# A second mixture moved into the last steps of the attention loop: sorted units for thirteen groups, all experts for the last three

## The chip, the cores and the metric

The kernel runs on one core of one Trainium2 chip. The metric is device microseconds of one execution; lower is better. Times of the trace are microseconds from the start of the profiled span. The engines are TensorE (PE, its weight loads PEld), VectorE (DVE), ScalarE (ACT), GpSimd (POOL) and SyncE (SP, which issues transfers); a q behind a name (SPq, PEq) is the engine's sequencer.

## The reference, cut to what matters

`x` and a context of 64 x 64 tokens of 128 numbers go through two layers, each an attention and a mixture of experts, with gated residuals. The part at stake is the last one: a routed linear layer over eight experts, of which each token takes the best.

```python
x = x + tanh(g_xattn[0]) * attention_0(layernorm(x), ctx, ctx)          # 16 heads, causal by chunks of 32
x = x + tanh(g_ffn[0])   * mixture_0(layernorm(x))                      # top 2 of 8, gated, hidden 256
x = x + tanh(g_xattn[1]) * attention_1(ctx, layernorm(x), mask)         # 16 heads of 64
x = x + tanh(g_ffn[1])   * mixture_1(layernorm(x))
def mixture_1(x):                                                       # x: [64, 64, 128]
    probs = softmax(x @ router_w.T + router_b)                          # 8 experts
    top1, weights = argmax(probs), max(probs)
    return (x @ expert_w[top1].T + expert_b[top1]) * weights            # per token, 128 x 128 each
```

All is fp32.

## The kernel before

The 4096 tokens are 32 tiles of 128 rows (`NT`), two tiles a group (`GT`), 16 groups (`NG`). Every engine has its own program, written out by hand in order; they meet at semaphores, and an instruction that waits holds up all that is behind it on its engine. Blocks (`nc.Block()`) follow one another: `setup`, `attention0`, `mixture0`, `attention1_main`, `mixture1`; a block ends when every engine has reached its end.

`attention1_main` goes through steps g from -2 to 18, each of eight slots u (`each_group`). Several groups are under way at once. In step g, group g has its softmax, group g + 1 its projections; the output products of group g - 1 end in slots 0 to 4, are turned in slot 6, and the residual is added. Group g - 2 is normalised (POOL, slots 0 to 3; ACT, slot 4), turned (slot 5) and routed (slot 7). For group g - 3, DVE finds expert, weight and place in fourteen small instructions (`route_steps`), and POOL writes its rows in slot 5 by an indirect transfer to an expert's part of a table in HBM (`sort.dram`, L1559): 258 numbers a row, the normalised row, the residual row, the weight and the token's number. So steps 16 to 18 hold ever less attention: in step 16 the last output products, in 17 the last normalisation, in 18 the last routing.

`mixture1` is a block by itself. DVE makes a table from the counts (L1640 to L1657, seventeen instructions, each waiting for the one before): which 128 rows and which expert each of 39 units has (`UNITS` = 32 + 7). Per unit SP reads the row offset into a register (L1602) and loads the rows (L1603), up to four ahead; TensorE turns them (L1611); ACT copies the turned rows (L1631); TensorE multiplies a row of ones with the expert's bias (L1622, fp32) and the turned rows with the expert's matrix (L1623, fp32); DVE weighs and adds the residual (L1665); POOL scatters the rows to the output (L1677). Rows that belong to no token get a number past the end, and the scatter's bound drops them.

Of the kernel before, what the change touches and what calls it, by code (L numbers as in the profile page):

```python
# [4 lines left out]
F32 = mybir.dt.float32  # L5
# [21 lines left out]
UNITS = NT + E - 1  # L27
PITCH = CAP + P
FAR = float(1 << 20)
ROUTE1 = 14  # L30
AHEAD = 4
# [328 lines left out]
def setup(nc, v, io):  # L360

    with ExitStack() as ctx:
# [5 lines left out]
        with nc.Block() as block:  # L368

            @block.sync  # L370
            def _(sp):

                first = slice(0, FIRST_GROUPS * GT)
                for tile, tokens in ((v.xa, io["x"]), (v.cx, io["ctx_1024"])):
                    sp.dma_start(tile[:, first], tokens[:, first]).then_inc(v.first_loaded, 16)

            @block.scalar
            def _(act):
                for name, tile in (("L0_xattn_Wq", v.wq0), ("L0_xattn_Wk", v.wk0), ("L0_xattn_Wv", v.wv0), ("L0_xattn_Wo", v.wo0)):
                    act.dma_start(tile[:], io[name]).then_inc(v.weights0_loaded, 16)  # L380
                for name, col in (("L0_xattn_bq", 0), ("L0_xattn_bk", 1), ("L0_xattn_bv", 2)):
                    act.dma_start(v.vec0[:, col:col + 1], io[name].rearrange("(d a) -> d a", a=1)).then_inc(v.weights0_loaded, 16)
                act.dma_start(v.bo_row[:], io["L0_xattn_bo"].rearrange("(a d) -> a d", a=1).broadcast_to([3, D])).then_inc(v.weights0_loaded, 16)
                for name, col in (("g_xattn", 0), ("g_ffn", 2)):
                    act.dma_start(v.gate[:, col:col + 2], io[name].rearrange("(a d) -> a d", a=1).broadcast_to([P, 2])).then_inc(v.weights0_loaded, 16)

            @block.gpsimd
            def _(pool):
# [14 lines left out]
                nc.gpsimd.memset(v.sort.one_row[:], 1.0)  # L403
# [30 lines left out]
def attention0(nc, v, io):  # L434
# [9 lines left out]
    with ExitStack() as ctx:  # L444
# [44 lines left out]
        with nc.Block() as block:  # L489

            @block.sync
            def _(sp):
# [22 lines left out]
                sp.dma_start(v.sort.b_row[:], io["L1_ffn_expert_b"].rearrange("(a e) d -> a (e d)", a=1)).then_inc(v.sort.bias_loaded, 16)  # L515
# [124 lines left out]
            def _(act):  # L640
# [50 lines left out]

                act.wait_ge(v.first_loaded, 32)

                def weights():

                    act.wait_ge(v.weights0_loaded, 160)
                    nc.scalar.activation(v.tgate[:], v.gate[:], ACT.Tanh).then_inc(v.gates_ready, 1)
                    act.wait_ge(weights_ready, 2)
# [181 lines left out]
def mixture0(nc, v):  # L880
# [5 lines left out]
    with ExitStack() as ctx:  # L886
# [18 lines left out]
        product_done, high_done, low_done = sem("product_done"), sem("high_done"), sem("low_done")  # L905

# [17 lines left out]
        with nc.Block() as block:  # L924
# [142 lines left out]
            def _(dve):  # L1067
                def step(u, inside):
# [9 lines left out]
                    if inside(u) and u - FIRST_STATS in range(NT):  # L1078
                        nc.vector.bn_stats(v.ctx_stat6[:, u - FIRST_STATS, :], v.cx[:, u - FIRST_STATS, :])
                    if u - COMBINE_AT in range(3) and inside(u):  # L1080
# [13 lines left out]
                FIRST_STATS, COMBINE_AT = 4, FIRST_UNIT[1] + 8  # L1094
# [47 lines left out]
def attention1_main(nc, v, w, sort):  # L1142
# [7 lines left out]
    with ExitStack() as ctx:  # L1150
# [20 lines left out]

        ps_s = [pb(f"c_ps_s{i}", [P, 4, KEYS]) for i in range(2)]
# [13 lines left out]
        token_ready = sem("token_ready")  # L1186
        banks_opened, masked = sem("banks_opened"), sem("masked")

        with nc.Block() as block:
# [20 lines left out]

            @block.tensor
            def _(pe):
                def step(g, par, pairs):
                    for u in range(U):
# [28 lines left out]
                        if u == 0 and there(g + 1):  # L1243
# [3 lines left out]
                            if there(g - 3):  # L1247
                                pe.wait_ge(route, ROUTE1 * (g - 3) + 1)
# [4 lines left out]
                        if u == 2 and there(g - 3):  # L1253
                            pe.wait_ge(route, ROUTE1 * (g - 3) + 6)
# [9 lines left out]
                        if u == 3 and there(g + 1):  # L1264
                            pe.wait_ge(kv_t_ready, 2 * (g + 1) + 2)
                            pe.wait_ge(lat_low, g + 2)
                            if there(g - 3):
                                pe.wait_ge(route, ROUTE1 * (g - 3) + 9)
# [3 lines left out]
                        if u == 5 and there(g - 2):  # L1272
# [3 lines left out]
                            if there(g - 3):  # L1276
                                pe.wait_ge(route, ROUTE1 * (g - 3) + 9)
# [29 lines left out]
                        if there(gq):  # L1307
# [8 lines left out]
                            last.then_inc(q_done, 1)  # L1316

# [4 lines left out]
                each_group(pe, step)  # L1322

            @block.scalar
            def _(act):
                def seed_mask(g, u):

                    nc.scalar.activation(ps_s[u % 2][:], w.keep[:, GB * g + u % GB, :].unsqueeze(1).broadcast_to([P, 4, KEYS]),  # L1328
                                         ACT.Identity, bias=w.minus_huge[:, 0:1], scale=3e38).then_inc(masked, 1)

# [4 lines left out]
                def step(g, par, pairs):  # L1335
                    for u in range(U):
# [41 lines left out]
                        if u == 1 and there(g - 3):  # L1378
                            act.wait_ge(route, ROUTE1 * (g - 3) + 3)
                            nc.scalar.activation(exps[:], shifted[:], ACT.Exp).then_inc(exps_ready, 1)  # L1380
                        if u == 4 and there(g - 2):
                            act.wait_ge(v.normed3, g - 1)
                            if there(g - 4):
# [434 lines left out]
```

## Time and profile before

| | us |
|---|---|
| median of 3 runs (lowest, highest) | 1048.99 (1044.96, 1049.54) |
| the profiled execution | 1048.28 |
| its span, first to last instruction | 1046.6 |
| busy in the span: PE, DVE, ACT, POOL | 918.6, 716.0, 720.8, 580.2 |
| mean granted clock of TensorE | 0.925 |

The execution is 1.7 us longer than its span. Busy time is counted by instruction; a stretch's length less an engine's busy time is that engine's idle time. A granted clock of 1.0 is 2.4 GHz, 0.5 is 1.2 GHz.

### The profile page before, as it was taken

Reading aid. Unit: us, or ns where it says so; the run is one execution under the profiler, and the core shown is the slowest. Engines: PE = TensorE matmul, PEld = TensorE weight load, DVE = VectorE, ACT = ScalarE, POOL = GpSimd, SP = SyncE. Lnnn points to the kernel's source line nnn. Section 1 sums busy time; section 2 is a strip of 40 time slices with the busy share of each in tenths; the row PEclk is TensorE's granted clock in tenths of the full one; section 3 lists DMA queues with packets and bytes.
Section 4 is the critical chain, followed back from the end, with each engine's and each line's share of the span. In section 5 each row is a group of like instructions: output and inputs, shape, how many; then the busy total and the mean of one; then the engine's idle time right before and its main releaser. Section 6 shows DMA issues by size and latency. Waiting matters only on the chain. (4 is left out here: it accounts for less than half of the span.)

```text
span 1046.6 us, 20736 instructions
## 1 busy us (share of the span) xinstructions
PE 918.6 (88%) x6149; PEld 809.0 (77%) x6149; DVE 716.0 (68%) x1893; ACT 720.8 (69%) x2133; POOL 580.2 (55%) x1066
## 2 busy tenths in 40 slices
PE   1899998994599999699999999999999999970897
PEld 1687877883498898689899899899899899860564
DVE  3887779761656564688788888888888888753222
ACT  2688777773256565488988989988989988850111
POOL 5456556577574010755667666767666554442454
PEclk9999999997699999899999999999999999995555
DMA  8900000000474553000000000000000000000332
GB/s 333 350 2 2 1 1 1 6 21 24 153 243 161 186 188 132 24 8 12 9 9 22 20 19 22 19 9 22 20 20 20 12 1 12 11 22 21 101 114 66
DMA packets 43589, 63.19 MB, mean 60 GB/s; under 512 B 8383, under 2 KB 32580, under 8 KB 42841
## 3 DMA queue, kind: packets, MB, share of 16 engines
q1 hardware_dynamic: 35298, 46.87, 13.2%
q0 software_dynamic: 6880, 14.73, 4.4%
q8 instruction: 53, 0.87, 0.4%
q14 instruction: 56, 0.45, 0.1%
q10 hardware_dynamic: 1302, 0.27, 0.1%
HBM read 26.15 MB, written 24.09 MB: 48 GB/s over the span
## 5 line engine op out<-in xcount | busy, mean ns | idle before, releaser
L1554 POOL TENSOR_TENSOR turned_w<-turned_w,c_recip 128x512 f32<-128x512 f32 x128 | 133.1, 1040 | 151.1 <-DVE c_recip L1414 142.3
L1366 ACT ACTIVATE turned_w<-c_ps_s,c_neg_max 128x128 f32<-128x128 f32 x512 | 181.4, 380 | 5.9 <-DVE c_neg_max L1419 5.4
L1225 PE MATMUL c_ps_s<-c_kv_t,c_q_t 128*128 128x128 f32 x1024 | 140.3, 280 | 9.2 <-ACT c_ps_s L1328 8.5
L1225 PEld LDWEIGHTS c_ps_s<-c_kv_t,c_q_t 128*128 128x128 f32 x1024 | 124.2, 191 | 19.2 <-issue 16.5
L1347 ACT ACTIVATE c_y_h<-c_ps_y 128x512 fp32r<-128x512 f32 x128 | 76.4, 597 | 53.8 <-PE c_ps_y L61 53.7
L1366 ACT ACTIVATION_READ_ACCUMULATOR turned_w<-c_ps_s,c_neg_max 128x1 f32 x512 | 113.0, 221 | 0.0
L1424 DVE TENSOR_TENSOR c_y_l<-c_ps_y,c_y_h 128x512 fp32r<-128x512 f32 x128 | 87.9, 687 | 36.2 <-ACT c_y_h L1347 35.9
L1433 DVE COPY c_q_t<-c_ps_q 128x512 f32<-128x512 f32 x128 | 87.8, 686 | 13.8 <-PE c_ps_q L61 13.6
L1328 ACT ACTIVATE c_ps_s<-c_keep,c_minus_huge 128x512 f32<-128x512 uint8 x128 | 89.2, 698 | 2.9 <-PE c_ps_s L1319 2.9
L840 POOL TENSOR_TENSOR a_normed<-a_probs,a_recip 128x768 f32<-128x768 f32 x32 | 47.4, 1480 | 75.4 <-DVE a_recip L742 75.3
L1429 DVE TENSOR_TENSOR c_probs_l<-c_ps_t,c_probs_h 128x512 fp32r<-128x512 f32 x128 | 87.1, 680 | 0.0
L1419 DVE TENSOR_REDUCE c_neg_max<-c_ps_s 128x4 f32<-128x512 f32 x128 | 85.6, 669 | 0.3 <-PE c_ps_s L1225 0.3
L61 PE MATMUL c_ps_o<-c_y_h,n_h 128*128 128x256 f32 x256 | 82.7, 323 | 0.7 <-DVE c_y_l L1424 0.7
L61 PE MATMUL c_ps_q<-c_lat_h,m_h 128*128 128x256 f32 x256 | 75.3, 294 | 2.9 <-DVE c_lat_l L1438 2.9
L285 POOL DMA_INDIRECT moe_rows<-moe_dram,place x64 | 65.6, 1026 | 21.2 <-DMA moe_dram<-b_made 9.3
L1241 PEld LDWEIGHTS c_ps_t<-ident,turned_w 128*128 128x128 f32 x512 | 63.7, 141 | 17.1
L1241 PE MATMUL c_ps_t<-ident,turned_w 128*128 128x128 f32 x512 | 76.6, 272 | 0.0
L276 POOL DMA_INDIRECT sorted_rows<-xa,place x64 | 62.6, 978 | 25.2 <-issue 18.5
L1354 ACT ACTIVATE c_probs_h<-c_ps_t 128x512 fp32r<-128x512 f32 x128 | 76.3, 596 | 0.1
L61 PE MATMUL c_ps_q<-c_lat_l,m_h 128*128 128x256 f32 x256 | 72.5, 283 | 0.0
L61 PE MATMUL c_ps_q<-c_lat_h,m_l 128*128 128x256 f32 x256 | 72.5, 283 | 0.0
L61 PE MATMUL c_ps_o<-c_y_l,n_h 128*128 128x256 f32 x256 | 71.9, 281 | 0.0
(330 smaller groups left out, 2684.8 us busy)
## 6 DMA issues: line engine op xcount, KB each, us to landing
b_own_up<-up_w SPq DMA_DIRECT2D x46, 256.0 KB, 2.4
b_staged<-sorted_rows SPq DMA_DIRECT2D x46, 128.0 KB, 2.4
moe_dram<-b_made SPq DMA_DIRECT2D x46, 128.0 KB, 2.1
d_staged<-sorted_rows SPq DMA_DIRECT2D x39, 129.0 KB, 2.1
sorted_rows<-zero_rows SPq DMA_DIRECT2D x1, 3456.0 KB, 21.6
sorted_rows<-zero_rows SPq DMA_DIRECT2D x1, 2432.0 KB, 13.3
up_w<-in_L_ffn_w_up SPq DMA_DIRECT2D x1, 2048.0 KB, 13.7
xa<-in_x SPq DMA_DIRECT2D x1, 1536.0 KB, 7.0
```

The source lines that it names most:

```text
L61: last = nc.tensor.matmul(out, a, b, start=start and i == 0, stop=stop and i == 2)
L1225: last = nc.tensor.matmul(bank[:, i], q_t[:, b, h:h + 2].rearrange("p h s -> p (h s)"), kv_t[par ^ flip][:, b], start=False, stop=i == 3, ...
L1241: last = nc.tensor.transpose(ps_t[:, i * P:(i + 1) * P], normed[u % 2][:, i], v.ident[:])
L1328: nc.scalar.activation(ps_s[u % 2][:], w.keep[:, GB * g + u % GB, :].unsqueeze(1).broadcast_to([P, 4, KEYS]), ACT.Identity, bias=w.minus_h ...
L1347: nc.scalar.activation(y_h[:, HH * half:HH * (half + 1), b * SEQ:(b + 1) * SEQ], ps_y[:].rearrange("p (h s) -> p h s", h=HH), ACT.Copy).th ...
L1354: nc.scalar.activation(probs_h[:], ps_t[:], ACT.Copy).then_inc(probs_high, 1)
L1366: last = nc.scalar.activation(probs[us % 2][:, i], ps_s[us % 2][:, i], ACT.Exp, bias=neg_max[us % 2][:, i:i + 1], accum_out=sums[us % 2][: ...
L1419: nc.vector.tensor_reduce(neg_max[us % 2][:], ps_s[us % 2][:], AX.X, ALU.max, negate=True).then_inc(max_ready, 1)
L1424: nc.vector.tensor_tensor(y_l[:, HH * half:HH * (half + 1), b * SEQ:(b + 1) * SEQ], ps_y[:].rearrange("p (h s) -> p h s", h=HH), y_h[:, HH ...
L1429: nc.vector.tensor_tensor(probs_l[:], ps_t[:], probs_h[:].bitcast(F32), ALU.subtract).then_inc(probs_low, 1)
L1433: nc.vector.tensor_copy(q_t[:, :, 2 * pair:2 * pair + 2].rearrange("p b h s -> p h b s"), ps_q[pair % 2][:].rearrange("p h (b s) -> p h b ...
L1554: nc.gpsimd.tensor_tensor(normed[u1 % 2], probs[u1 % 2], recip[u1 % 2][:].unsqueeze(2).broadcast_to([P, 4, KEYS]), ALU.mult).then_inc(norm ...
```

## The change

- `mixture1` is gone as a block. Its units run inside `attention1_main`: unit k in slot k of steps 16 to 18 (24 slots), the others behind the loop (`each_slot_left`). On each engine `unit(k)` stands at the end of a slot.
- Only the first 13 groups are sorted (`SPARSE`): 26 tiles, 33 units. The table's seventeen instructions stand in DVE's slots 3 to 7 of step 15 (`table_step`).
- The last 3 groups multiply each tile with all eight experts (`dense_products`: two banks of 512 columns, in slot 7 of step r + 2 and slot 1 of step r + 3 for the two tiles of group r). ACT scales each expert's part by the token's weight or zero (`part_dense`), DVE sums the eight and adds them to the residual (`add_dense`), and SP stores the tile. They are not scattered to the table and need fewer routing instructions (`dense_steps`).
- The bias is one bf16 product of three rows, the bias split in high, middle and low parts. DVE splits it in seven steps during seven late units of `mixture0` (`split_bias`).
- The output scatter has no bound. Rows of no token go to the rows of the last four tiles (`SCRAP`), which SP stores once the scatters have landed.
- Row offsets and expert columns are read into registers eight at a time. Units are loaded each to a place of its own, in tensors no longer in use; the result overwrites the residual in place.
- The first bias and gate loads are issued by SP, not ACT, and the gate's tanh stands ahead of ACT's first wait.

```diff
+AHEAD = 4
+SPARSE = 13
+SPARSE_TILES = GT * SPARSE
+UNITS = SPARSE_TILES + E - 1
+SCRAP = BATCH * SEQ - AHEAD * P
+LOADS = 4
+BATCH_OF_VALUES = 8
...
+            SLOTS_LEFT, ONE_BANK = 3 * U, 6
+            def unit_bank(m):
+                return ps_o[:, 0:D] if m > ONE_BANK and m % 2 else ps_q[1][:, 0, 0:D]
+            def each_slot_left(unit):
+                for k in range(SLOTS_LEFT, UNITS + 1):
+                    unit(k)
+            @block.sync
+            def _(sp):
+                sp.wait_ge(table, 13)
+                for i in range(2):
+                    sp.wait_ge(sort.scattered[i], 16 * GT * len(range(i, SPARSE, 2)))
+                for k in range(UNITS):
+                    if k % BATCH_OF_VALUES == 0:
+                        _, rows_at = nc.values_load_multi_w_load_instructions(offset_row[0:1, k:min(k + BATCH_OF_VALUES, UNITS)],
...
+                    if k >= LOADS:
+                        sp.wait_ge(unit_turned, k - LOADS + 1)
+                    sp.dma_start(unit_rows[k], sort.dram[bass.ds(rows_at[k % BATCH_OF_VALUES], P), :]).then_inc(unit_loaded[k % LOADS], 16)
+                for n in range(SPARSE_TILES, NT):
+                    sp.wait_ge(dense_added, n - SPARSE_TILES + 1)
+                    i = n - (NT - AHEAD)
+                    if i >= 0:
+                        sp.wait_ge(sort.stored[i], 16 * len(range(i, UNITS, AHEAD)))
+                    sp.dma_start(rows_out[n * P:(n + 1) * P, :], v.xb[:, n, :]).then_inc(v.dense_stored, 16)
...
             @block.tensor
+                def unit(k):
+                    if k == 0:
+                        pe.wait_ge(table, 15)
+                        pe.wait_ge(q_ready, 8 * NG)
...
+                    if k < UNITS:
+                        pe.wait_ge(unit_loaded[k % LOADS], 16 * (k // LOADS + 1))
+                        if k:
+                            pe.wait_ge(unit_copied, k)
+                        nc.tensor.transpose(ps_q[0][:, 0, 0:P], unit_rows[k][:, 0:D], v.ident[:]).then_inc(unit_turned, 1)
+                    if k >= 1:
+                        m = k - 1
+                        pe.wait_ge(unit_copied, m + 1)
+                        if m == ONE_BANK + 1:
+                            pe.wait_ge(out_copied, NG)
+                        elif m:
+                            pe.wait_ge(unit_done, m if m <= ONE_BANK else m - 1)
+                        col = cols.pop(m)
+                        nc.tensor.matmul(unit_bank(m), v.ones_row[:], sort.b_three[:, bass.ds(col, D)], start=True, stop=False)
+                        nc.tensor.matmul(unit_bank(m), unit_hat_t[m % 2][:], sort.e_t[:, bass.ds(col, D)], start=False, stop=True
+                                         ).then_inc(expert_done, 1)
+                def dense_products(r, t):
...
+                    for half, bank in enumerate(dense_banks[t]):
+                        wide_cols = slice(half * 4 * D, (half + 1) * 4 * D)
+                        nc.tensor.matmul(bank, v.ones_row[:], sort.b_three[:, wide_cols], start=True, stop=False)
+                        last = nc.tensor.matmul(bank, hat3_t[:, t * P:(t + 1) * P], sort.e_t[:, wide_cols], start=False, stop=True)
+                    last.then_inc(dense_done, 1)
...
+                        if u == 7 and dense(g - 2):
+                            dense_products(g - 2, 0)
+                        if u == 1 and dense(g - 3):
+                            dense_products(g - 3, 1)
+                        if g >= NG:
+                            unit(U * (g - NG) + u)
...
             @block.scalar
+                def unit(k):
+                    if k < UNITS:
+                        act.wait_ge(unit_turned, k + 1)
+                        if k >= 2:
+                            act.wait_ge(expert_done, k - 1)
+                        nc.scalar.activation(unit_hat_t[k % 2][:], ps_q[0][:, 0, 0:P], ACT.Copy).then_inc(unit_copied, 1)
+                def part_dense(r, t, half):
...
+                    for e in range(4 * half, 4 * half + 4):
+                        last = nc.scalar.activation(parted[t][:, e], dense_banks[t][half][:, (e % 4) * D:(e % 4 + 1) * D], ACT.Copy,
+                                                    scale=dense_w[:, t, e:e + 1])
+                    last.then_inc(dense_parted, 1)
...
             @block.vector
+                def unit(k):
+                    if k >= 1:
+                        m = k - 1
...
+                        nc.vector.tensor_scalar(targets[:, m:m + 1], unit_rows[m][:, 2 * D + 1:2 * D + 2], outside[:, m:m + 1], None, ALU.max)
+                        dve.wait_ge(expert_done, m + 1)
+                        nc.vector.scalar_tensor_tensor(unit_rows[m][:, D:2 * D], unit_bank(m), unit_rows[m][:, 2 * D:2 * D + 1],
+                                                       unit_rows[m][:, D:2 * D], ALU.mult, ALU.add).then_inc(unit_done, 1)
+                def add_dense(r, t):
...
+                    nc.vector.reduce_sum(dense_sum[:], parted[t].rearrange("p e d -> p d e"), AX.X).then_inc(dense_summed, 1)
+                    dve.wait_ge(dense_summed, n + 1)
+                    nc.vector.tensor_tensor(v.xb[:, tile, :], dense_sum[:], v.xb[:, tile, :], ALU.add).then_inc(dense_added, 1)
...
             @block.gpsimd
+                def unit(k):
+                    if k >= 1:
+                        m = k - 1
+                        pool.wait_ge(unit_done, m + 1)
+                        if m >= AHEAD:
+                            pool.wait_ge(sort.stored[m % AHEAD], 16 * (m // AHEAD))
+                        nc.gpsimd.indirect_dma_start(out=rows_out, out_offset=bass.IndirectOffsetOnAxis(ap=targets[:, m:m + 1], axis=0),
+                                                     in_=unit_rows[m][:, D:2 * D], in_offset=None).then_inc(sort.stored[m % AHEAD], 16)
...
-        mixture1(nc, v, w, out)
```

## Rows read from the trace of the kernel before

**Rows 1.** Busy time by stretch: stretch, length, then each engine.

```profile
core 0: us, PE busy (x) PEld busy (x) DVE busy (x) ACT busy (x) POOL busy (x), PEclk, DMA share, GB/s
390.00:900.00 510.00, 495.09 (x3694) 452.30 (x3693) 407.24 (x1031) 435.78 (x1497) 305.69 (x614) 0.99 0.07 22
...
916.00:932.00 16.00, 12.96 (x88) 10.84 (x87) 9.34 (x23) 12.33 (x41) 6.34 (x7) 1.00 0.05 18
932.40:940.80 8.40, 6.26 (x45) 5.30 (x45) 4.40 (x21) 2.66 (x7) 4.95 (x15) 1.00 0.06 19
940.80:947.30 6.50, 1.97 (x11) 1.38 (x10) 2.48 (x14) 1.78 (x5) 4.68 (x14) 0.70 0.11 41
...
942.00:944.00 2.00, 0.26 (x4) 0.17 (x4) 1.54 (x9) 0.18 (x1) 1.47 (x6) 0.87 0.00 0
980.00:1010.00 30.00, 29.78 (x87) 19.93 (x87) 8.36 (x36) 4.90 (x18) 16.95 (x18) 0.50 0.38 110
```

**Rows 2.** The chain that ended last: start, us, what.

```profile
971.49 0.72 PE d_ps_y L1622 x2
972.21 0.72 PE d_ps_y L1623 x2
972.93 0.21 PE d_ps_x L1611
...
1040.64 0.98 POOL out_tokens L1677
```

**Rows 3.** Timeline about the seam: start, us, engine, instruction, idle before.

```profile
932.41 0.50 PE L61 MATMUL c_ps_y<-c_probs_h,c_kv_h 128*128 128x512 f32 x1 [0.42 <-DVE c_probs_l L1429]
...
950.97 0.96 POOL L1559 DMA_INDIRECT sorted_rows<-d_rows,d_place  x1 [0.28 <-POOL d_rows L1546]
952.24 0.96 POOL L1559 DMA_INDIRECT sorted_rows<-d_rows,d_place  x1 [0.30 <-issue]
960.98 0.10 POOL L1670 MEMSET d_nothing<- 128x8 f32 x1 [7.78 <-POOLq L1189]
...
967.24 0.24 DVE L1657 TENSOR_SCALAR d_outside<-d_again,d_lane 128x39 f32<-128x39 f32 x1
...
970.02 0.45 PE L1611 MATMUL d_ps_x<-ident,d_staged 128*128 128x128 f32 x1 [21.14 <-DMA d_staged<-sorted_rows]
```

**Rows 4.** Groups by line from 970 on; the scatter's landing.

```profile
L1677 POOL DMA_INDIRECT out_tokens<-d_done,d_targets x39 | 38.4, 983 | 41.6 <-DVE d_done L1665 26.3 <-issue 15.4
...
L1665 DVE SCALAR_TENSOR_TENSOR d_done<-d_ps_y,d_staged 128x128 f32<-128x128 f32 x39 | 13.7, 351 | 51.2 <-PE d_ps_y L1623 51.2
L1631 ACT ACTIVATE d_hat_t<-d_ps_x 128x128 f32<-128x128 f32 x39 | 10.8, 277 | 77.9 <-PE d_ps_x L1611 77.9
...
DMA to landing us min/median/max: 2.1/2.4/4.2
```

**Rows 5.** SP's reads of a row offset: ns min/median/max, first and last start.

```profile
L1602 SPq TENSOR_LOAD <-d_offset_row x39: 262/267/308, 967.0 to 1032.9; - x39
L1602 SPq FUSED_REGOPS  x39: 152/152/164, 967.3 to 1033.2; - x39
```

**Rows 6.** Timeline of a late unit of the first mixture.

```profile
378.13 1.03 PE L972 MATMUL b_ps_g<-b_xn,b_own_up 128*128 128x256 f32 x4
...
379.00 1.05 PE L992 MATMUL b_ps_d<-down_w,b_hidden 128*128 x8
...
379.83 0.69 DVE L1071 SCALAR_TENSOR_TENSOR b_gated<-b_tanh,b_ps_g 128x512 f32<-128x512 f32 x1 [0.76 <-ACT b_tanh L1040]
...
382.67 0.69 DVE L1071 SCALAR_TENSOR_TENSOR b_gated<-b_tanh,b_ps_g 128x512 f32<-128x512 f32 x1 [0.76 <-ACT b_tanh L1040]
```

**Rows 7.** A group of the second attention, whole span: busy us, mean ns, idle before.

```profile
L1366 ACT ACTIVATE turned_w<-c_ps_s,c_neg_max 128x128 f32<-128x128 f32 x512 | 181.4, 380 | 5.9 <-DVE c_neg_max L1419 5.4
```

**Rows 8.** Timeline: TensorE's first work.

```profile
17.78 0.66 PE L613 MATMUL a_ps_aux<-ident,a_x_hat 128*128 128x128 f32 x2 [17.78 <-DVE bk_four L823]
```

**Rows 9.** Timeline: a bf16 product of the routing.

```profile
935.69 0.18 PE L1258 MATMUL c_ps_x<-c_chosen,before 128*128 128x16 bf16 x1
```

More of the change, by code:

```diff
@@ L1252, in step @@
                             last.then_inc(hat_turned, 1)
-                        if u == 2 and there(g - 3):
-                            pe.wait_ge(route, ROUTE1 * (g - 3) + 6)
+                        if u == 2 and there(g - 3) and not dense(g - 3):
+                            pe.wait_ge(route, route_base(g - 3) + 6)
                             if there(g + 1):
@@ L1382, in step @@
                             act.wait_ge(v.normed3, g - 1)
-                            if there(g - 4):
+                            if there(g - 4) and not dense(g - 4):
                                 act.wait_ge(sort.scattered[par], 32 * pairs - 32)
@@ L1386, in step @@
                                 at = GT * (g - 2) + t
-                                nc.scalar.activation(sort.rows[par][:, t, 0:D], v.xb[:, at, :], ACT.Identity, scale=v.rstd3[:, bass.ds(at, 1)],
+                                last = nc.scalar.activation(sort.rows[par][:, t, 0:D], v.xb[:, at, :], ACT.Identity, scale=v.rstd3[:, bass.ds(at, 1)],
                                                      bias=v.shift3[:, bass.ds(at, 1)])
-                            nc.scalar.activation(sort.rows[par][:, :, D:2 * D], v.xb[:, bass.ds(GT * (g - 2), GT), :], ACT.Copy).then_inc(hat3_ready, 1)
+                                if dense(g - 2) and t == GT - 1:
+                                    last.then_inc(hat3_ready, 1)
+                            if not dense(g - 2):
+                                nc.scalar.activation(sort.rows[par][:, :, D:2 * D], v.xb[:, bass.ds(GT * (g - 2), GT), :], ACT.Copy).then_inc(hat3_ready, 1)
                         if u == 5 and there(g - 2):
@@ L1397, in step @@
                             nc.scalar.activation(kv_h[1 - par][:], ps_x[:].rearrange("p (b d) -> p b d", b=GB), ACT.Copy).then_inc(kv_high, 1)
+                        if g >= NG:
+                            unit(U * (g - NG) + u)
+                        if dense(g - 3) and 2 <= u < 6:
+                            part_dense(g - 3, u // 2 - 1, u % 2)
                 each_group(act, step)
+                each_slot_left(unit)
             @block.vector
@@ L1462, in step @@
                             last.then_inc(x3_stats, 1)
+                        if dense(g - 3) and u in (4, 6):
+                            add_dense(g - 3, u // 2 - 2)
+                        if g >= NG:
+                            unit(U * (g - NG) + u)
                 def residual(g):
@@ L1478, in route_steps, with route_step1 @@
+                def route_step1(r, par, i, done):
                     wide, rows = [P, GT, E], sort.rows[1 - par]
-                    if i or there(r - 1):
-                        dve.wait_ge(route, ROUTE1 * r + i)
+                    if done:
+                        dve.wait_ge(route, done)
+                    if i in (14, 15):
+                        if dense(r - 1):
+                            dve.wait_ge(dense_parted, 4 * (r - SPARSE))
+                        last = nc.vector.tensor_scalar(dense_w[:, i - 14], chosen[:, i - 14], rows[:, i - 14, 2 * D:2 * D + 1], None, ALU.mult)
@@ L1542, in step @@
                                 v.norm3_part(pool, g - 2, i)
-                        if there(g - 3) and u == 5:
-                            pool.wait_ge(route, ROUTE1 * (g - 2))
+                        if there(g - 3) and not dense(g - 3) and u == 5:
+                            pool.wait_ge(route, route_base(g - 2))
                             nc.gpsimd.tensor_copy(sort.rows[1 - par][:, :, 2 * D + 1], sort.token[:, bass.ds(GT * (g - 3), GT)]).then_inc(token_ready, 1)
@@ L1555, in step @@
                                                     ).then_inc(normed_ready, 1)
-                        if there(g - 3) and u == 5:
+                        if there(g - 3) and not dense(g - 3) and u == 5:
                             for t in range(GT):
```

301 lines of the change are left out of this document (170 added, 131 removed).

## The prediction

> **What bounds the kernel now.** Read the engines by stretch first [rows 1]. From 390 to 900 us, the sixteen groups of the second attention, TensorE is busy 495 of 510 us at the full clock; the change leaves that loop's body as it is, so nothing is to be won there. The stretch that it rewrites begins at 932.4, where step 16 of the loop begins (the last group's last value product, [rows 3]), and ends with the span at 1046.6: 114.2 us. In it TensorE is busy 6.3 of 8.4 us to 940.8 and 2.0 of 6.5 us to 947.3, and its granted clock falls from 1.0 to 0.5 (2.4 to 1.2 GHz) in two microseconds of which it works 0.26. It stays at 0.5 for the rest, although from 980 to 1010 it counts as busy 29.8 of 30 us.
>
> The timeline of the seam comes next [rows 3]. POOL starts its last sorted scatter at 952.24; its next instruction, the first of the next block, starts at 960.98, and 7.8 us of that is idle. The table on DVE ends at 967.48 and the first unit is turned at 970.02. So 17 us pass with TensorE idle, one block end and one table long.
>
> Last, the chain that ended last [rows 2]. From 971 to 1039 it runs on TensorE: per unit 0.72 us of bias product, 0.72 of expert product, 0.21 of transpose when nothing is late (0.21 is the shortest that recurs; up to 0.48 when a load is late). The units hold 39 x 1.76 = 68.6 us of the span, at half clock, with TensorE as the bound. It ends on POOL: the last scatter starts at 1040.64, 0.98 long, and 5.0 us after its end the span is over.
>
> **What goes.** The block end (7.8), the table as an exposed stretch (961.7 to 970.0, 8.3 with the first load), six of 39 units (10.6), and of the other 33 the fp32 bias pair of 0.72, which becomes one bf16 product. No bf16 product of 128 columns stands in the trace; the nearest [rows 9], 16 columns wide, shows 0.18. I take 0.15; the bounds are 0.02 and 0.72. A unit then asks TensorE for 0.21 + 0.15 + 0.72 = 1.1 us at half clock, and about 0.5 at full.
>
> **What comes, step by step of the loop.**
>
> *Step 15.* The seventeen table instructions now stand between DVE's attention work. They took 5.8 us in a row; DVE is busy 9.3 of the 16 us from 916 to 932 [rows 1], so they fit, though some delay the next maximum or split. I take 1.0 us; bounds 0 (all in gaps) and 5.8 (none).
>
> *Step 16* is 8.4 us of TensorE's order today. Its order is fixed, so all that is inserted adds, unless it fills a wait. Two dense products: four 256-column fp32 instructions start 0.87 us before the next group does [rows 6], 0.217 each at full clock, so a 512-column product of two instructions is 0.87, its bf16 bias 0.22 by the same rate for one pass, and a tile of two banks 2.2: 4.4 for both. Eight units: five stand behind output products of the attention, which hide the copy, 0.5 each; three wait for their own chain, 0.85 each (0.35 on DVE [rows 4], 0.3 of product, 0.2 of handovers, an estimate): 5.1. Reading eight column numbers into registers: one read is 0.27 and each value's arithmetic 0.15 [rows 5], so 0.27 + 8 x 0.15 = 1.5, exposed once; the second batch falls where PE waits for ACT. Step 16: 8.4 + 4.4 + 5.1 + 1.5 = 19.4. The bounds of a batch are 0 (the queue ahead covers it) and 8 x 0.42 = 3.4, one read per value.
>
> The Trainium skill (Runtime: NRT & Kernel Launch, Instruction fetch mechanics) gives about 0.2 us per register for a register load even in bulk; by that an estimate for a batch is 8 x 0.2 + 8 x 0.15 = 2.8, and with five batches on TensorE the sum would be up to 6.5 us later, 1022. The one-value rows agree in size; no row here shows a batch.
>
> *Step 17*, which I put wholly at half clock. Units 8 x 1.1 = 8.8. Two dense tiles at twice 2.2: 8.8. In four slots ACT scales four 128 x 128 pieces of a dense bank; the nearest row is the exponential of the same shape from PSUM, 0.38 [rows 7], so a slot holds 4 x 0.38 + 0.28 = 1.8 on ACT against 1.1 on TensorE: 4 x 0.7 = 2.8. Normalising and turning the last group's rows and the router add 1.9 as they do today. Together 22.3. *Step 18*: 8.8 + 4.4 + 2.8 = 16.0.
>
> *The ten units left.* Here POOL ends last. A scatter is 0.98 with 0.3 to 0.7 of issue before it: two in a row without a bound on the rows start 1.27 apart (950.97 and 952.24, [rows 3]); with the bound, 15.4 us of issue in 23 cases [rows 4] is 0.67 each, so 1.65. I take 1.3, so 13.0; bounds 11 (TensorE's 1.1) and 16.5.
>
> *The end.* From unit to scatter 0.7 of issue, scatter 0.98, landing 2.4 [rows 4]. New behind it: the last four dense tiles share their rows with the scrap of the scatters, so SP stores them only after all have landed: 0.42 of SP's own as for a register and an issue today [rows 5], and 2.1, the shortest landing of a scatter [rows 4]. Closing as today, 1046.6 - 1041.6 - 2.4 = 2.5. Together 9.1.
>
> *At nothing.* The seven bias-splitting instructions on DVE in the first mixture are 3 rows of 1024, about 1.35 us each at the rate of the 512-wide instruction there [rows 6]; a unit there is 2.84 us long (379.83 to 382.67), DVE spends twice 0.69 on it and waits 0.76 for ACT before one of the two [rows 6], and the product that reads the result comes two units later. If that cover fails, 7 x 0.6 = 4 us. The first bias loads go to SP's queue instead of ACT's, ahead of the second part of x: TensorE's first work waits for DVE until 17.78 [rows 8], and DVE for normalised rows, not for weights; if it failed, some 2.5 us for six issues. POOL's constants in group 3 lie in its 204 idle us of the main loop [rows 1].
>
> **The sum.** 932.4 + 1.0 + 19.4 + 22.3 + 16.0 + 13.0 + 9.1 = 1013.2 of span. The profiled execution took 1048.28 for a span of 1046.6, 1.7 more (and 0.7 under the median of the runs): 1014.9, about 1015.
>
> **Rivals.**
>
> *The clock holds through steps 17 and 18.* At full clock the slots are bound by ACT (four at 1.8) and POOL (four at 1.3), the dense tiles are 2.2 and the rest 1.4: 18.2 and 14.6 instead of 22.3 and 16.0, the rest as before: 1009.4. For it: dense products come every few microseconds, and today's fall followed a stretch of 0.26 in 2 us. Against it: the units did not bring the clock back in 30 us of busy engine. The Trainium skill (TensorE: Matmul & The Clock Gate, Part 1) has half clock as the state after idling and full clock after sustained activity. By that rule dense products hold the clock, and the time is this rival's; the fall after idling agrees with it, the units at 0.5 do not.
>
> *POOL alone is the bound.* 33 x 1.28 + two normalisations of 3.0 (POOL's 4.95 of step 16 less two scatters of 0.98, [rows 1]) = 48.2 from 936, then 2.4 + 0.42 + 2.1 + 2.5: 991.6 of span, 993. For it: POOL has the longest instruction per unit. Against it: TensorE's fixed order has 20 us of waits and dense work in which no unit ends.
>
> *Half clock from step 16, and scatters still at 1.65.* Step 16's products double, 12 more, and the ten last units give 3.5 more: 1031. For it: the new waits thin TensorE's work at the start of step 16. Against it: the clock was 1.0 there with TensorE busy three quarters, and the change adds work.
>
> *Slower: loads one at a time.* If a slot had to hold its own load, 0.42 of register, 2.1 of landing and 1.1 of products, it would be 3.6 long, and 34 slots 122: 932.4 + 1 + 122 + 9.1 + 1.7 = 1066. It decides from 3.1 us a slot. For it: TensorE stands in order at each unit's load, with the attention's rest queued behind, ACT and DVE waiting for that. Against it: four loads are in flight, as today, when 39 units went through at 1.76.
>
> **Chances.** The forecast 0.52 (own range 1005 to 1025); full clock 0.17, POOL-bound 0.14, half clock and slow scatters 0.13, loads one at a time 0.04. Half a per cent, 5 us, is about what a measurement tells from no change. Faster by over 0.5%: 0.95; within: 0.02; slower: 0.03. The range leaves out the last rival and half of the edges: 993 to 1033.
>
> **What would show it.** Right: no block end before the span's last microseconds; table rows between 917 and 933; unit transposes from about 935; step 18 over near 991; one bf16 bias product under 0.2 us; scatters 1.3 us apart at the end; a granted clock of 0.5 from about 953. Wrong: a clock of 1.0 to 990; ACT or DVE, not TensorE, with the waits in steps 17 and 18; TensorE waiting for unit loads; the attention's last output product much later than 945.

## The result and the profile after

The changed kernel takes 1017.78 us (median of four runs, 1014.01 to 1020.53) against 1046.97 for the kernel before beside it: a ratio of 0.971, 95% interval 0.969 to 0.973. The forecast was 1015, with 993 to 1033 around it. The profiled execution took 1017.33 for a span of 1015.6, against 1013.2 in the sum.

Busy time by stretch, with the columns of [rows 1] (stretch, length, each engine, granted clock, DMA share, GB/s):

```profile
932.00:944.00 12.00, 11.40 (x55) 6.67 (x53) 4.94 (x22) 2.76 (x10) 2.86 (x9) 1.00 0.26 70
944.00:956.00 12.00, 10.26 (x34) 6.09 (x34) 7.05 (x16) 5.54 (x21) 5.73 (x9) 0.62 0.28 85
956.00:968.00 12.00, 8.97 (x34) 4.38 (x33) 6.07 (x24) 4.95 (x19) 7.44 (x16) 0.93 0.29 83
968.00:980.00 12.00, 12.00 (x30) 5.71 (x29) 5.57 (x21) 3.21 (x14) 4.48 (x6) 0.50 0.27 79
980.00:992.00 12.00, 10.24 (x27) 4.53 (x25) 4.89 (x14) 5.31 (x22) 4.04 (x5) 0.50 0.24 70
992.00:1004.00 12.00, 11.18 (x40) 6.96 (x39) 6.41 (x22) 2.77 (x11) 8.22 (x10) 0.50 0.52 143
```

The seam of [rows 3], with TensorE idle, is gone: it now works 8.97 to 12 of each 12 us. The granted clock falls in the second stretch, comes back to 1.0 at 957, in the third, and is 0.50 (1.2 GHz) from 968 to the end.

TensorE's timeline (start, us, instruction, idle before in brackets):

```profile
932.41 0.39 PE L1345 MATMUL c_ps_s<-d_b_three,ones_row 3*128 3x512 bf16 x1
932.73 1.13 PE L1346 MATMUL c_ps_s<-e_t,c_hat_t 128*128 128x512 f32 x2
...
934.66 0.80 PE L66 MATMUL c_ps_y<-c_probs_h,c_kv_h 128*128 128x512 f32 x1
...
947.00 0.45 PE L1322 MATMUL c_ps_q<-ident,cx 128*128 128x128 f32 x1 [1.74 <-issue]
...
952.77 2.08 PE L1346 MATMUL c_ps_s<-e_t,c_hat_t 128*128 128x512 f32 x2
...
957.87 0.30 PE L1322 MATMUL c_ps_q<-ident,cx 128*128 128x128 f32 x1
...
966.34 0.30 PE L1322 MATMUL c_ps_q<-ident,cx 128*128 128x128 f32 x1 [2.65 <-issue]
...
977.45 0.42 PE L1322 MATMUL c_ps_q<-ident,xa 128*128 128x128 f32 x1
...
989.11 0.45 PE L1322 MATMUL c_ps_q<-ident,xa 128*128 128x128 f32 x1 [1.76 <-issue]
```

A dense bank takes 0.32 + 1.06 at full clock and 0.53 + 2.01 at half. Three idle stretches stand before the transposes of units 4, 12 and 20, 6.1 us together; there the program reads eight expert columns into registers. Those reads have rows of their own (line, durations min/median/max in ns, first and last start); the third row is a price that the prediction did not have, DVE's sum over the eight experts of a dense tile:

```profile
L1315 PEldq FUSED_REGOPS  x33: 146/146/151, 934.0 to 998.7; - x33
...
L1315 PEldq TENSOR_LOAD <-d_expert_col x5: 305/592/644, 933.4 to 998.3; - x5
...
L1723 DVE TENSOR_REDUCE e_dense_sum<-c_q_t x6: 1874/1888/1900, 945.4 to 992.1; 128x128 f32<-128x1024 f32 x6
```

The chain that ended last, which answers to [rows 2], shows a unit at half clock (0.21, 0.21, 0.72: 1.15 instead of 1.76), two of the sums, and POOL at the end:

```profile
977.65 0.21 PE c_ps_q L1322
977.87 0.21 PE c_ps_o L1331
978.08 0.72 PE c_ps_o L1332 x2
...
988.56 1.90 DVE e_dense_sum L1723
...
992.14 1.91 DVE e_dense_sum L1723
...
1009.02 0.97 POOL out_tokens L1847
```

POOL's timeline over the last scatters:

```profile
991.43 0.97 POOL L1847 DMA_INDIRECT out_tokens<-xa,d_targets  x1 [2.21 <-DVE xa L1714]
...
995.02 0.97 POOL L1847 DMA_INDIRECT out_tokens<-xa,d_targets  x1 [1.34 <-DVE xa L1714]
996.29 0.97 POOL L1847 DMA_INDIRECT out_tokens<-xa,d_targets  x1 [0.30 <-issue]
...
1009.02 0.97 POOL L1847 DMA_INDIRECT out_tokens<-c_q_t,d_targets  x1 [0.31 <-DMA out_tokens<-c_q_t,d_targets]
```

From 995.02 the last twelve go out 1.27 apart. TensorE begins its last unit product at 1005.36, and POOL its last scatter 3.7 us later.

### The profile page after: what moved, and what is told of

Read it like the earlier page. It is cut to its first block, busy times and chain, and to the rows that moved or that the text cites. A ratio compares the mean times of both kernels' runs of the same rounds, so it can differ in the third digit from the quotient of the medians.

```text
span 1015.6 us, 20513 instructions
## 1 busy us (share of the span) xinstructions
PE 907.9 (89%) x6110; PEld 791.4 (78%) x6110; DVE 727.5 (72%) x1891; ACT 730.8 (72%) x2172; POOL 569.5 (56%) x1051
## 3 DMA queue, kind: packets, MB, share of 16 engines
q1 hardware_dynamic: 36028, 46.49, 13.3%
## 4 chain that ended last, share of the span: by engine, by line
PE 42%; ACT 10%; issue 3%; DVE 2%; POOL 1%; DMA 0%; ACTq 0%; POOLq 0%
PE c_ps_s L1361 11%; PE c_ps_y L66 8%; PE c_ps_o L66 7%; PE c_ps_q L66 6%; PE c_ps_t L1377 4%; ACT turned_w L1528 3%; ACT c_ps_s L1471 2%; ACT c_probs_h L1516 2%; ACT c_kv_t L1535 1%; ACT c_y_h L1509 1%; PE c_ps_s L1346 1%; POOL out_tokens L1847 1%; PE c_ps_q L1332 1%; PE c_ps_x L1406 1%; PE c_ps_x L1415 1%
## 5 line engine op out<-in xcount | busy, mean ns | idle before, releaser
L1605 DVE COPY c_q_t<-c_ps_q 128x512 f32<-128x512 f32 x128 | 87.7, 686 | 13.7 <-PE c_ps_q L66 13.4
L844 POOL TENSOR_TENSOR a_normed<-a_probs,a_recip 128x768 f32<-128x768 f32 x32 | 47.4, 1482 | 74.5 <-DVE a_recip L746 74.3
```

Of the source, the lines that this page charges most:

```text
L1605: nc.vector.tensor_copy(q_t[:, :, 2 * pair:2 * pair + 2].rearrange("p b h s -> p h b s"), ps_q[pair % 2][:].rearrange("p h (b s) -> p h b ...
```

## The experiments

Ratios are to the kernel before, run beside each. The profiles of kernels that do the same up to 930 us reach the second attention (the first product of its block) between 416.6 and 421.6, so a median carries, by my estimate from that spread, some 2 us that no edit made. "Tail" is what the edits can touch: in one profile, from the first dense product to the end of the span. Each tail is one execution's; that of `bound`, whose scatters show no cost of its edit, is 0.9 longer than the changed kernel's, so a difference of 1 us between two tails says nothing.

| kernel | median us | ratio (95%) | tail us |
|---|---|---|---|
| changed kernel | 1017.78 | 0.971 (0.969 to 0.973) | 1015.6 - 932.4 = 83.2 |
| before_bias | 1040.54 | 0.993 (0.990 to 0.996) | |
| before_bias8 | 1029.73 | 0.982 (0.980 to 0.983) | |
| units_behind | 1025.44 | 0.977 (0.975 to 0.980) | 1027.1 - 933.5 = 93.6 |
| bound | 1017.25 | 0.970 (0.968 to 0.973) | 1017.2 - 933.1 = 84.1 |
| ahead6 | 1013.21 | 0.967 (0.966 to 0.969) | 1011.5 - 929.1 = 82.4 |
| sums_late | 1015.46 | 0.968 (0.966 to 0.971) | 1015.5 - 934.4 = 81.1 |
| batch_moved | 1014.14 | 0.968 (0.966 to 0.970) | 1011.9 - 930.7 = 81.2 |
| dense_thin (leaves work out) | 1003.27 | 0.958 (0.956 to 0.960) | 999.0 - 929.1 = 69.9 |
| filler2 | 1009.08 | 0.963 (0.961 to 0.966) | 1008.8 - 933.0 = 75.8 |
| best_a | 1010.84 | 0.962 (0.960 to 0.965) | 1010.3 - 933.9 = 76.4 |
| best_b | 1011.31 | 0.962 (0.960 to 0.965) | 1010.0 - 930.8 = 79.2 |
| last_tile | 1004.72 | 0.960 (0.958 to 0.962) | 1003.0 - 928.7 = 74.3 |

**The bias alone, in the kernel before (before_bias).**

```
- nc.tensor.matmul(ps_y[u % 2][:, 0:D], w.one_row[:], w.b_row[:, bass.ds(col, D)], ...)
+ nc.tensor.matmul(ps_y[u % 2][:, 0:D], v.ones_row[:], w.b_three[:, bass.ds(col, D)], ...)
```

> The kernel before with one part of the change alone: the units' bias as a bf16 product of three rows, split on DVE in the first mixture; blocks, 39 units and the bound on the scatter's rows as before. Theory of the prediction: a unit asks TensorE for 0.21 + 0.21 + 0.72 = 1.15 us instead of 1.76, and POOL's scatter with its bound, 1.65, sets the pace: 39 x 0.11 = 4 us less, about 1044. Rival: the bound costs nothing, POOL could go at 1.27 and the units follow at 1.27 to 1.3: 39 x 0.47 = 18 less, about 1030. Second rival: the bias product is hidden anyway, 1048.

It took 1040.5, between the two, and by neither reason. Its scatters come mostly in threes, 1.28 apart with the bound still on them, and then a gap. The chain shows what the gap is: a load, the transpose, DVE, SP's register, and the next load.

```profile
1003.05 2.11 DMA d_staged<-sorted_rows
1005.21 0.47 PE d_ps_x L1635
1005.90 0.74 PE d_ps_y L1647 x2
1006.66 0.36 DVE d_done L1689
1007.04 0.35 SPq L1626
1007.83 2.20 DMA d_staged<-sorted_rows
```

The four tiles for loads are freed only when DVE has ended a unit; at 1.76 a unit that was enough (TensorE's waits for loads behind the first came to 1.0 us in the kernel before), at 1.15 it is not (11.1 us). Eight tiles (before_bias8: `LOADS = 8` for `AHEAD` in SP's loads and their readers) test that.

> The kernel before with the bf16 bias as in the earlier run and eight tiles for the units' loads instead of four. If the loads set the pace there (a load is asked for when DVE has ended the unit four before, and takes 2.1 us and more), the units now follow POOL at 1.27 to 1.3 instead of 1.49 on average: 39 x 0.2 = 8 us less than 1040.5, about 1032. If POOL's waits come from TensorE or DVE, no change: 1040.

It took 1029.7. In the waits of TensorE by what ended them (us in total, times, longest), the loads go from 15 waits to two, first in the bias kernel, then with eight tiles; about 21 us of each is the wait for the first load.

```profile
PE d_ps_x L1635 <- DMA d_staged<-sorted_rows: 32.1, 15, 21.0
```

```profile
PE d_ps_x L1636 <- DMA d_staged<-sorted_rows: 21.7, 2, 21.1
```

So the old order of blocks already gives 19 of the 30 us (1.85 of 2.9% by the ratios), once the bias is short and the loads are deep enough. The change has both: each unit has a tile of its own, and a load waits only for the transpose four units back.

**The units behind the loop (units_behind).** `SLOTS_LEFT = 0`, and no unit in the steps.

> The changed kernel with all 33 units behind the loop instead of in its last three steps. Theory of the prediction's terms: the steps without units take 32 to 37 us (8.4, the dense tiles 2.65 or 4.9 each, ACT's parts, the router), then POOL's 33 x 1.27 = 42 run alone: 935 + 35 + 2 + 42 + 6.6 + 1.7 = 1022, so the interleaving gives 4 us. Rival: the units were hidden in waits of the attention and the dense tiles, and all 33 are exposed, 1035. Second rival: POOL's rate alone counts and it starts 35 us later: 1040.

1025.4, 3 above the expected. The first unit ends on DVE at 972.7, 39 us after the first dense product; ahead of it stands one of DVE's sums over the experts (1.9), which the expected time did not have. The last scatter starts 48 after that, 1.5 a unit, with three of the register reads in it again. Running units in the last steps is worth 7 us by the ratios, 10.4 by the tails. Between this kernel and before_bias8 lie 4 us by the ratios, in which the block end, the exposed table, six units fewer and the dense products stand together; no run takes them apart.

**The bound back on the scatters (bound).** `bounds_check=BATCH * SEQ - 1, oob_is_err=False`.

> The changed kernel with the bound on the rows of the output's scatters back. If the bound costs POOL 0.38 per scatter (1.65 against 1.27), the last twelve scatters, which run one behind the other, cost 12 x 0.38 = 4.5 more: about 1022, and they start 1.65 apart. If the 1.65 of before was the wait for TensorE's units and not the bound, no more than 1 us: 1018, still 1.27 apart.

```profile
1009.33 0.98 POOL L1847 DMA_INDIRECT out_tokens<-c_q_t,d_targets  x1 [0.30 <-issue]
1010.61 0.98 POOL L1847 DMA_INDIRECT out_tokens<-c_q_t,d_targets  x1 [0.31 <-DMA out_tokens<-c_q_t,d_targets]
```

1.28 apart with it, 1.27 without: it costs 0.01 a scatter, and nothing in the time. The 0.67 of issue of [rows 4] was not the bound's price.

**Six lanes of scatters (ahead6).** `AHEAD = 6`. A lane is one of the semaphores that scatters take in turn; with four, a scatter waits until the one four before it has landed.

> The changed kernel with six lanes of scatters instead of four, all six dense tiles as scrap. If POOL's own rate of 1.27 a scatter sets its last run, nothing changes: 1018. If the waits for landings that the chain shows there (lanes released three times) hold POOL, two more lanes free it: 1014 to 1016. The stores of all six tiles then stand behind the landings: up to 0.7 more.

The median is 4.6 lower, but in the profiles the second attention began 3.1 earlier (416.55 against 419.63); the tail is 0.8 shorter, which by `bound` says nothing. The last scatters are still 1.27 apart, now with no landing named before any of them: POOL's own rate sets them, and the landings in the chain came just in time.

**The last sums late (sums_late).** The two `add_dense` of group 15 behind the last unit.

> The changed kernel with the sums of the last dense group (two reductions of 1.9 us and two additions on DVE) moved behind the last unit. Theory: POOL's two waits of 2.2 and 1.3 us for DVE, before its last run of scatters, go, and the last scatter starts 3.5 us sooner: 1014; the sums then run while the last scatters go out and cost nothing. Rival: POOL only waits elsewhere, since TensorE gives a unit every 1.15 us and had itself waited only 0.8 us for DVE: 1017. Second rival: the stores of the last tiles become late: 1019.

The tail is 2.1 shorter, but 0.7 of it stands before the edit: from the first dense product to the transpose of unit 20 it takes 56.0 us here and 56.7 in the changed kernel. POOL's wait of 1.34 goes, the one of 2.2 stays (1.95): it was less the sum that held the unit there than the third read of columns on TensorE (1.76 idle before unit 20). So of the 3.5 us that the theory gave the sums, some 1.3 are theirs alone. In best_a below, with both moved, POOL waits 0.47 there.

**The reads of columns moved (batch_moved).**

```
- if k < UNITS and (k == 0 or k % BATCH_OF_VALUES == BATCH_OF_VALUES // 2):
+ BATCHES = {0: (0, 8), 7: (8, 16), 15: (16, 24), 17: (24, UNITS)}
+ if k in BATCHES:
```

> The changed kernel with the reads of the expert columns moved: behind the dense products in slots 7, 15 and 17 of the units instead of slots 4, 12, 20 and 28. Theory 1: TensorE's idle 6.1 us before the transposes of units 4, 12 and 20 is the reads alone, and the two falls of the granted clock (at 947 and 968) follow these idle stretches: the idle goes, the clock stays at 1.0 through the dense tile at 952, units reach POOL 6 to 9 us sooner, and the end comes 4 to 8 us sooner, 1010 to 1014. Theory 2: the clock falls at about the same places whatever the reads do; 6 us less on TensorE, of which POOL's queue of scatters at the end gives back a part: 1013 to 1016. Theory 3: POOL's rate alone sets the end: 1018.

Theory 2: the tail is 2.0 shorter, and the clock falls as before (0.72 in 944 to 956, 0.50 from 968). The idle put down to issue is gone, but other waits stand where it stood; the longest of TensorE's waits are now:

```profile
PE c_ps_x L1414 <- ACT d_rows L1548: 3.1, 2, 2.0
PE c_ps_q L1321 <- ACT d_hat_t L1479: 1.4, 2, 1.1
```

ACT's `d_rows` is the last group's normalised rows, which wait for POOL; and POOL normalises between scatters, a few instructions at a time. TensorE's waits from 930 on still come to 7.1 us, against 7.9 (6.1 of them before the reads) in the changed kernel: most of that idle stood over such waits. And since TensorE still idled ahead of both falls, up to 1.98 us at 964.65, the run does not say whether idle makes the clock fall.

**Dense products of 8 columns for 512 (dense_thin).**

> The changed kernel with 8 of each 512 columns of the dense products: the mixture of the last three groups is left out, waits and order stay. Theory of the prediction: the six dense tiles hold TensorE for 22.9 us (2.75 + 2.65 + 4.9 + 2.65 + 5.0 + 4.95); without them POOL's 33 scatters at 1.27 and two normalisations set the end, 940 + 42 + 6 + 6.6: about 994 to 998. Rival: the dense tiles run in TensorE's waits and cost little: 1012 to 1018. Second rival: without the dense products the clock falls earlier, and half of the gain is lost: 1003 to 1008.

The tail is 13.3 shorter, not 20. The stretches 932 to 944, 944 to 956 and 956 to 968 show why:

```profile
932.00:944.00 12.00, 9.27 (x53) 7.57 (x53) 5.78 (x21) 5.72 (x22) 4.78 (x8) 0.86 0.27 71
944.00:956.00 12.00, 9.36 (x44) 6.42 (x42) 8.03 (x31) 5.21 (x21) 7.63 (x15) 0.71 0.43 117
956.00:968.00 12.00, 10.85 (x41) 7.82 (x42) 7.74 (x23) 4.75 (x18) 7.29 (x10) 0.50 0.31 89
```

The second rival: without the wide dense products the clock falls earlier, first at about 935 behind 1.51 us of idle, and after a return at 939 it is 0.50 from 949 on, where the changed kernel has 0.93 from 956 to 968. Everything else on TensorE is longer there.

**Products that nobody reads, in the idle stretches (filler2).**

```
+ FILLER = {4: 2, 12: 3}
+ if k in FILLER:
+     pe.wait_ge(route, route_base(NG + k // U - 3) + 1)
+     for _ in range(FILLER[k]):
+         nc.tensor.matmul(ps_x[:], v.ident[:], sort.e_t[:, 0:4 * D], start=True, stop=True)
```

> The changed kernel with products that nobody reads (fp32, 512 columns) where TensorE idled before the granted clock fell: two before unit 4, three before unit 12. Theory 1: the clock falls because of these idle stretches; filled, it stays at 1.0 through the dense tiles at 952, 971 and 979, 2.65 each instead of 4.9 to 5.0: 6.9 less on TensorE, the end 3 to 6 sooner: 1012 to 1015. Theory 2: the clock falls all the same, from the units' short products: the filler costs what of its 4.4 us does not fit the idle: 1018 to 1020.

Below theory 1's range: 1009.1, the tail 7.4 shorter, by five added products.

```profile
944.00:956.00 12.00, 11.32 (x53) 6.33 (x51) 8.14 (x22) 6.51 (x25) 6.41 (x10) 1.00 0.33 91
956.00:968.00 12.00, 10.99 (x43) 5.70 (x42) 6.70 (x24) 6.81 (x26) 9.37 (x18) 0.98 0.38 110
968.00:980.00 12.00, 11.85 (x32) 4.79 (x31) 5.71 (x25) 1.86 (x8) 3.87 (x4) 0.74 0.24 68
980.00:992.00 12.00, 8.82 (x31) 5.31 (x31) 7.71 (x20) 5.78 (x24) 6.76 (x7) 0.55 0.48 129
```

The clock holds to 967. The dense tile at 952 takes 1.4 a bank instead of 2.5; the one at 968 runs at half all the same, and the next at full again.

**Put together.** best_a adds the late sums and the third read at unit 17; best_b also six lanes and one more unread product before unit 14.

> The changed kernel with three edits together: the products nobody reads before units 4 and 12, the sums of the last dense group behind the last unit, and the third read of eight expert columns moved from unit 20 to unit 17, behind a dense tile. If POOL's waits for DVE (2.2 and 1.3 us, behind the two sums) and for the third read (2.2) are what is left before its last run of scatters, it starts that run up to 5.5 us sooner than with the products alone: 1003 to 1005. If TensorE's half clock from 982 on holds the units instead, they come 1.15 us apart and 2 to 3 us are won: 1006 to 1007.

> As the run before, with six lanes of scatters and one more unread product before unit 14, where TensorE works in short pieces ahead of the dense tile that ran at half clock. If the clock then holds through that tile, 2.35 us less for 0.9 of product, some of it in TensorE's idle 0.6: 1 to 2 us below the run before. If the clock falls all the same, or POOL alone counts by then: the same within 1 us.

By the medians neither is better than the products alone. The traces show a gain and a loss. These are the first and the last scatter of the last 17, in filler2 and then in best_a:

```profile
978.99 0.97 POOL L1852 DMA_INDIRECT out_tokens<-xa,d_targets  x1 [1.99 <-DVE xa L1719]
...
1002.27 0.97 POOL L1852 DMA_INDIRECT out_tokens<-c_q_t,d_targets  x1 [0.30 <-DMA out_tokens<-c_q_t,d_targets]
```

```profile
983.12 0.96 POOL L1853 DMA_INDIRECT out_tokens<-xa,d_targets  x1 [4.69 <-DVE xa L1718]
...
1003.63 1.06 POOL L1853 DMA_INDIRECT out_tokens<-c_q_t,d_targets  x1 [0.30 <-DMA out_tokens<-c_q_t,d_targets]
```

In best_a they take 20.5 us, 1.27 apart but for one, instead of 23.3: the sums and the read give 2.8. But they start 3.2 later, counted from the first dense product. In best_a and best_b the clock was 0.50 from 968 to 980, with nearly all of the last group's two dense tiles in it, where filler2 ran the second of them at full clock; POOL stood 4.0 and 4.7 us (best_b: 5.8 and 5.2) without a unit. The product that best_b adds came when the clock had fallen already (at 964.54, and it took 2.04 us).

How the clock goes there differs between runs of one kernel. filler2 took 1006.8 and 1007.6 us at a mean granted clock of 0.960 and 0.959, and 1010.5 and 1012.2 at 0.954 and 0.952. best_a took 1005.0 at 0.961, and 1008.7 to 1012.0 at 0.951 to 0.955. The profiles are of the 1010.5 and the 1012.0.

**The last dense tile behind the last unit (last_tile).** Its `dense_products` on TensorE, `part_dense` on ACT and the sum on DVE go behind each engine's last unit; the third read stands at unit 15.

> As the first of the two combined kernels (unread products before units 4 and 12, last sums late), and the last dense tile's products, its eight scalings on ACT and its sum moved behind the last unit; the third read of columns stands at unit 15. Theory: POOL then has no 4.7 us without a unit ahead of its last run of 17 scatters, the run starts that much sooner, and the dense tile takes TensorE, ACT and DVE while the scatters go out: 3 to 5 us less than the combined kernel, ratio to the kernel before 0.957 to 0.960. Rival: the chain of the late tile (5 us of products at half clock, 3 on ACT, 2.2 on DVE, 2.4 of store) becomes the end itself: within 1 us of the combined kernel, 0.962.

1004.7, the lowest median of a kernel that leaves nothing out, 1.1% under the changed kernel by the ratios; its interval still overlaps those of filler2, best_a and best_b, and its tail is 2.1 under best_a's. Both theories hold a part. POOL's last 19 scatters go out without a gap, from 971.02 to 994.00; the chain then ends on the late tile, at half clock:

```profile
991.51 0.53 PE c_ps_y L1349
992.04 2.01 PE c_ps_y L1350 x2
994.05 0.54 PE c_ps_t L1349
994.58 2.02 PE c_ps_t L1350 x2
...
997.25 1.55 ACT c_q_t L1494 x6
...
998.83 1.89 DVE e_dense_sum L1730
```

## Why the prediction was right, step by step

The steps are bounded by the attention's last value product (935.3, where its second instruction starts; the first overlaps the dense tile ahead of it), the transposes of units 8, 16 and 24 (957.9, 977.5, 993.8) and POOL's last scatter (1009.0).

| term | forecast | measured | difference |
|---|---|---|---|
| start of step 16 | 933.4 | 935.3 | +1.9 |
| step 16 | 19.4 | 22.6 | +3.2 |
| step 17 | 22.3 | 19.6 | -2.7 |
| step 18 | 16.0 | 16.3 | +0.3 |
| ten units left, to the last scatter | 13.7 | 15.3 | +1.6 |
| from the last scatter's start to the end | 8.4 | 6.6 | -1.8 |
| end of the span | 1013.2 | 1015.6 | +2.4 |

The mechanism held: the seam is gone, TensorE's order sets the pace through step 18, and POOL's rate sets the end. The sizes of the parts held less well. The six differences come to 11.5 us without their signs and to 2.4 with them, so that the sum fits so closely is in part luck.

*Start.* The table cost less than the 1.0: from the block's first product to the value product ahead of it took 509.9 before (419.50 to 929.42) and 510.3 after (419.63 to 929.94), 0.4 more. But the first dense tile, which the order puts in step 15, was left out of the sum: 932.41 to 935.2, 2.8.

*Step 16.* The dense tile at 952 ran at half clock, 5 instead of 2.2, and the others took 2.7 (0.32 of bias and 1.06 a bank). The register batch, put at 1.5 and counted once, idled TensorE for 1.74 here, and for 2.65 and 1.76 in the two steps behind. A batch is 0.59 for the read of eight and 8 x (0.146 + 0.018) for what follows each, 1.9 of the sequencer. The Trainium skill (Runtime: NRT & Kernel Launch, Instruction fetch mechanics) has 0.2 a register even in bulk, for the runtime's register loads; the loads here differ, 0.305 for one value and 0.59 for eight, and the 2.8 worked out from it was too much.

*Step 17.* "Wholly at half clock" failed: the clock was back at 1.0 for its first half (0.93 from 956 to 968), and a unit took 0.73. Part of that gain stands against a read of eight (2.65 idle), for which this step had no term; but batch_moved shows that most of it only stood over the wait for the normalised rows. ACT's parts, put at 2.8, cost TensorE nothing.

*Step 18* is right by parts that were not: units of 1.15 for 1.1, the dense tile 4.9 for 4.4 and another read (1.76 idle) stand in place of ACT's 2.8, which cost TensorE nothing here either. DVE's sums of 1.9, which no term had, held POOL and not TensorE in this step.

*The ten units left.* POOL's 1.3 was right (1.27), and that POOL, not TensorE at 1.15, ends last. It had two scatters in arrears by then, 12 x 1.27: the last sums on DVE and the third read had held its units (sums_late, best_a). The bound on the rows, which one rival and the upper end of the range priced at 0.38 a scatter, costs 0.01.

*The end.* SP issues the last store at 1012.7, and 2.9 later all is over, where 2.1 of landing and 2.5 of closing had been added up (1046.6 - 1041.6 - 2.4 is 2.6, a slip of 0.1). That the two overlap is one reading; no run here shows it.

*At nothing.* The seven instructions that split the bias take 0.47 to 1.27 each (7 in 6.8 us of DVE). The units of the first mixture start 2.84 us apart with them as without, so they cost nothing. TensorE's first work is at 17.53 against 17.78 of [rows 8]. That row names `bk_four`, which is DVE's work on weights, not on normalised rows; but DVE came to it without an idle behind the rows (its wait, 3.4, is for POOL's shift), so the conclusion held.

The bias product is 0.16 at full clock and 0.21 at half, where 0.15 was taken. That no bf16 product of 128 columns stood in the trace of before was a misreading: the first attention has 32 of the same kind, and the instruction behind one starts 0.16 later, at a granted clock of 1.00.

```profile
215.59 0.23 PE L587 MATMUL a_ps_y<-a_bo_three,ones_row 3*128 3x128 bf16 x1
215.75 0.70 PE L577 MATMUL a_ps_o<-a_probs_t,a_v_exp 128*128 128x256 f32 x2
```

*The signs.* No block end, the table's rows from 918.3 to 932.4, units from 936.5, the attention's last output product at 945.0, scatters 1.27 apart: as forecast. Step 18 was over at 993.8 for 991, the clock was at 0.5 from 947 to 957 and from 968, not from 953 on, and the bias product is under 0.2 us at full clock only.

*The rivals.* The one with the clock held is nearest to filler2, 1009.1 where 1009.4 had been worked out. That the figures meet is chance: there the clock fell at 967, two thirds through step 17, and five more products and the reads are in the time. The Trainium skill (TensorE: Matmul & The Clock Gate, Part 1) has full clock after sustained activity and half after idling: the fall behind 1.74 us of idle at 945, and its absence with the stretch filled, agree; the 12.00 of 12 us busy at 0.50 from 968 do not. POOL as the only bound, 993, was not reached even by last_tile: its run of scatters without a gap starts only when the dense tiles let units through. Loads one at a time did not happen: no wait of TensorE on a unit's load is among its waits from 932 on. "Four in flight, as today" was nevertheless the wrong reason: before_bias has four in flight as before and waits for them at 1.15 a unit. In the change a load waits only for the transpose four units back; that this is what made four enough was not run by itself.

## What to carry to other kernels

Price every engine's part of a new step, the one that "adds up" at the end too: the 1.9 us reduction on DVE was in no sum, and two of them cost the queue that ends last some 1.3 us by themselves and, together with a register read, 2.8. When a product gets shorter, look for the loop that it covered: here loads, asked for late, kept 12 of the 19 us that the shorter bias could give, until there were tiles for eight. And before removing work from TensorE, see whether the work holds the granted clock: five products that nobody reads made this kernel 7 to 9 us faster (by the tail and by the median).

## What the runs showed of the hardware

In the changed kernel both falls of the granted clock to 0.50 followed idle stretches of TensorE, 1.74 and 2.65 us, with short products on either side; filled, they left it at 1.0 from 945 to 967. There it fell all the same, behind waits of 0.4 and 0.6 us. Nor did every idle stretch bring a fall: in dense_thin 1.51 us that ended at 933.0 was followed by half clock from 935, and 1.38 us that ended at 942.0 by full clock until 949. Its return is not settled: in the changed kernel one dense tile of 5 us, at 952, was followed by full clock, and two such tiles, from 971, were not; in dense_thin the clock came back at 939 without a wide dense product; and with the same unread products in both, filler2 had 0.74 from 968 to 980 and best_a 0.50. Runs of one kernel differ in it too, and their times by up to 7 us (best_a). Kernels that are alike up to the seam reach the second attention up to 5 us apart, which is why one median beside another says little under half a per cent here.
